# A graph layer with a mixture of experts: 24 expert steps of 256 rows and 8 of 128 instead of 32 of 256, and weights in a computed order of experts

**Trace summary.** One profiled execution on the slowest core, in us unless ns is written; L12 is line 12 of the kernel. 1 busy time (PEld: TensorE's weight loads), 2 busy tenths in 40 slices (PEclk: granted clock), 3 DMA queues, 4 the chain that ended last, 5 costly groups with the idle time before them and its releaser, 6 DMA issues. The chain is left out here.

```text
span 1229.2 us, 30360 instructions
## 1 busy us (share of the span) xinstructions
PE 985.6 (80%) x8472; PEld 841.8 (68%) x8473; DVE 839.5 (68%) x1808; ACT 669.7 (54%) x1828; POOL 683.1 (56%) x649
## 2 busy tenths in 40 slices
PE   5728888988677767867679999834999999999993
PEld 3516777777555545655568898723799899998982
DVE  5548777767776757788698887676985555555541
ACT  4526677677566656555556655420775544455440
POOL 2057777777767776766660000003888767677642
PEclk9859999999888889889889999555999999999997
DMA  5445555555555564745100000942753323333324
GB/s 158 141 123 163 149 154 160 157 158 158 151 147 153 151 186 137 198 131 140 50 2 0 1 0 1 337 140 89 223 141 57 49 43 49 50 51 49 44 31 126
DMA packets 78786, 136.70 MB, mean 111 GB/s; under 512 B 15778, under 2 KB 48748, under 8 KB 78496
## 3 DMA queue, kind: packets, MB, share of 16 engines
q0 software_dynamic: 33152, 69.83, 25.1%
q1 hardware_dynamic: 43104, 62.92, 16.1%
q10 hardware_dynamic: 2416, 2.62, 0.6%
HBM read 115.99 MB, written 22.53 MB: 113 GB/s over the span
## 5 line engine op out<-in xcount | busy, mean ns | idle before, releaser
L713 POOL DMA_INDIRECT rows<-table,src_i x384 | 377.8, 984 | 142.1 <-issue 108.8
L1083 PE MATMUL ps_sum<-wx,sel 128*128 128x264 f32 x976 | 269.2, 423 | 84.4 <-DVE wx L787 84.0
L1083 PEld LDWEIGHTS ps_sum<-wx,sel 128*128 128x128 f32 x976 | 189.7, 204 | 131.6 <-DVE wx L787 100.2
L961 ACT ACTIVATE sel<-iota_n,dst_e 128x128 f32 x488 | 155.7, 392 | 190.0 <-PE ps_sum L1083 169.7
L1264 ACT ACTIVATE e_hf<-e_ps_h,e_b 128x256 f32<-128x256 f32 x256 | 100.3, 474 | 151.0 <-PE e_ps_h L1212 150.9
L787 DVE TENSOR_TENSOR wx<-rows,ps_am 128x1024 f32<-128x1024 f32 x122 | 148.4, 1217 | 42.2 <-ACT ps_am L970 38.7
L1226 PE MATMUL e_ps_y<-w,e_hh 128*128 x1024 | 169.4, 273 | 0.0
L1212 PE MATMUL e_ps_h<-e_xh,w 128*128 128x256 bf16 x1024 | 162.0, 276 | 2.9 <-DVE e_xl L1289 2.9
L1833 POOL DMA_INDIRECT sums<-e_y,dest_i x64 | 112.4, 1756 | 71.6 <-DVE e_y L1900 57.1
L1226 PE MATMUL e_ps_y<-w,e_hl 128*128 x512 | 139.6, 273 | 0.0
L186 POOL DMA_INDIRECT xin_rows<-tokens,token_i x64 | 77.0, 1203 | 96.9 <-DVE token_i L1757 74.8
(11 more groups left out here) (368 smaller groups left out, 1888.0 us busy)
## 6 DMA issues: line engine op xcount, KB each, us to landing
dst_all<-dst_f SPq DMA_DIRECT2D x98, 256.0 KB
acc<-in_L_ffn_W_dram SPq DMA_DIRECT2D x12, 1024.0 KB, 5.6
rows<-table,src_i POOLq DMA_INDIRECT x392
w<-in_L_ffn_W_dram SPq DMA_DIRECT2D x4, 1024.0 KB, 8.4
tokens<-w SPq DMA_DIRECT2D x5, 640.0 KB, 9.7
sums<-acc SPq DMA_DIRECT2D x1, 3200.0 KB, 15.4
table<-agg SPq DMA_DIRECT2D x4, 660.0 KB, 4.3
acc<-in_x_dram SPq DMA_DIRECT2D x4, 640.0 KB, 9.5
```

Of the source, the lines that this page charges most:

```text
L713: nc.gpsimd.indirect_dma_start(rows[:, slot, j, :], None, k.table, bass.IndirectOffsetOnAxis(ap=k.src_i[:, j, g:g + 1], axis=0)).then_inc( ...
L961: m = nc.scalar.activation(sel[:, i % RING, j, :], k.iota_n[:, bass.ds(b * P, P)], ACT.Abs, scale=-1.0, bias=k.dst_e[:, j, bass.ds(g, 1)])
L1083: m = nc.tensor.matmul(ps_sum[i % 2][:], sel[:, s, j, :], wx[:, s, j, :], start=(j == 0), stop=(j == JG - 1))
```

**Timings so far.**

- time, median of 3 runs: 1227.8 us (1224.45 to 1229.77)
- profiled execution: 1231.01 us, its span 1229.2 us
- TensorE matmul busy: 985.6 us, 80% of the span
- VectorE busy: 839.5 us, 68%
- ScalarE busy: 669.7 us, 54%
- GpSimd busy: 683.1 us, 56%
- mean of one row load (L186), share gather (L1824), store (L1833) on GpSimd: 1203, 1053, 1756 ns

**Task.**

```python
def _L0_ffn_ref(x, Wr, br, ln_g, ln_b, W1, b1, W2, b2):   # D, E, H = 256, 8, 1024; TOP_K = 2
    logits = xt @ Wr + br
    probs = jax.nn.softmax(logits, axis=-1)
    top_p, top_idx = jax.lax.top_k(probs, TOP_K)
    weights = top_p / top_p.sum(axis=-1, keepdims=True)
    ...
    xe = xn[None, :, :] * ln_g[:, None, :] + ln_b[:, None, :]
    h = jax.nn.gelu(jnp.einsum('end,edh->enh', xe, W1) + b1[:, None, :], approximate=False)
    y = jnp.einsum('enh,ehd->end', h, W2) + b2[:, None, :]
    y_tok = jnp.transpose(y, (1, 0, 2))
    sel = jnp.take_along_axis(y_tok, top_idx[:, :, None], axis=1)
    out = (weights[:, :, None] * sel).sum(axis=1)

x = x + _L0_ffn_ref(_layernorm(x)[None], ...)[0]
```

**Patch.** The number of sub-blocks falls from 64 to 56 (3125 real nodes in place of 3200 padded ones; each expert's rows are rounded up to 128, not 256). Of each expert's blocks the even part goes to steps of two blocks and an odd one to a step of one block. The steps are 24 wide ones and then 8 narrow ones; the narrow ones are written out behind the loop. Experts with no wide step come last in an order computed in `route` (`order_weights`); the fetch of all weights but those of experts 0 and 1 waits for it, and TensorE finds an expert's weights by its slot in that order. Rows past node 3125 get no place. The word table has two rows (expert and slot) and is made behind the lists.

```diff
-MOE_STEPS = (NP * TOPK - EXP) // MP + EXP
-SUBS = MOE_STEPS * WIDE
+SUBS = (N * TOPK - EXP) // P + EXP
+WIDE_STEPS = (SUBS - EXP) // WIDE
+WIDE_SUBS = WIDE_STEPS * WIDE
+MOE_STEPS = WIDE_STEPS + SUBS - WIDE_SUBS
+FIXED = 2
-UNITS, AHEAD, SPARE_RAW, HEAD = 2 * EXP, 4, 3, 9
+UNITS, AHEAD, SPARE_RAW, HEAD = 2 * EXP, 2 * FIXED, 3, 9
...
 def fetch(k, a, sp, u):
...
+    if e >= FIXED:
+        e = sp.value_load(k.perm[0:1, e - FIXED:e - FIXED + 1], min_val=0, max_val=EXP - 1)
...
 def load_rows(nc, k, i):
-    for w in range(WIDE):
-        n = i * WIDE + w
+    for w in range(width_of(i)):
+        n = first_sub(i) + w
...
 def feed_forward(...):
+    def subs(i):
+        return 1 if narrow_from is not None and isinstance(i, int) and i >= narrow_from else width
+    def long(i):
+        return slice(0, subs(i) * P)
...
-                    m = nc.tensor.matmul(ps_h[q][:, b - q * half, :], w1[:, kt, b, :], xx[:, par, kt, :], start=(c == 0),
+                    m = nc.tensor.matmul(ps_h[q][:, b - q * half, long(i)], w1[:, kt, b, :], xx[:, par, kt, long(i)], start=(c == 0),
...
-        for v in range(width):
+        for v in range(subs(i)):
...
-        with pe.Fori((head - 1) // 2, (n - 2) // 2) as m:
+        looped = ((n if narrow_from is None else narrow_from) - 2) // 2
+        with pe.Fori((head - 1) // 2, looped) as m:
             steps(m * 2 + 1, 1, 2)
-        if n % 2:
-            steps(n - 2, 1, 1)
+        for i in range(2 * looped + 1, n - 1, 2):
+            steps(i, 1, min(2, n - 1 - i))
...
 def route(nc, k, a):
             sp.wait_ge(k.s_hi, SPARE_RAW)
+            sp.wait_ge(s_perm, 1)
             for u in range(AHEAD, AHEAD + SPARE_RAW):
                 fetch(k, a, sp, u)
...
-            link(nc.vector.tensor_scalar(per_e[:, 0, :], incl[:, TILES - 1, :], 1.0, float(MP - 1), ALU.max, ALU.add))
+            link(nc.vector.tensor_scalar(per_e[:, 0, :], incl[:, TILES - 1, :], float(P - 1), None, ALU.add))
...
+            nc.vector.tensor_scalar(halves[:, 0], per_ei[:], MP.bit_length() - 1, None, ALU.arith_shift_right)
+            link(nc.vector.tensor_scalar(halves[:, 1], per_ei[:], P.bit_length() - 1, 1, ALU.arith_shift_right, ALU.bitwise_and))
...
+            nc.vector.tensor_tensor(enc[:], rank[:], over_t(wide_rows[:]), ALU.is_ge)
...
+            link(nc.vector.tensor_tensor(enc[:], enc[:], over_t(split[:]), ALU.mult))
+            link(nc.vector.tensor_tensor(rank[:], rank[:], enc[:], ALU.add))
...
+            link(nc.vector.tensor_scalar(place_f[:, :, FULL], place_f[:, :, FULL], unreal[:, 0:1], None, ALU.add))
...
+            def order_weights():
+                ...
+                link(nc.vector.tensor_tensor(m, t.unsqueeze(1).to_broadcast(square), ahead.unsqueeze(2).to_broadcast(square),
+                                             ALU.is_equal))
+                link(nc.vector.tensor_tensor(m, m, ahead.unsqueeze(1).to_broadcast(square), ALU.mult))
+                link(nc.vector.tensor_reduce(have[:, FIXED:], m, AX_X, ALU.add))
+                nc.vector.tensor_copy(k.perm[:], have[:, FIXED:]).then_inc(s_perm, 1)
...
             for c in range(TILES * TOPK // CHUNK):
+                if c == 2:
+                    order_weights()
...
-            link(nc.vector.tensor_copy(k.step_word[:], word_f[:]))
...
             nc.vector.tensor_copy(k.slot_i[:], found[:, 0])
+            table = [1, MOE_STEPS, EXP - 1]
...
+            link(nc.vector.tensor_copy(k.words[:], word_f[:]))
...
 def experts(nc, k, a):
-        def ready(pe, i, second):
-            if isinstance(i, int) and i < EXP:
-                pe.wait_ge(k.s_lo, 2 * i + 1 + second)
+        def ready(pe, i, second, w):
+            if isinstance(i, int) and i < HEAD - 1:
+                pe.wait_ge(k.s_lo, w.slot * 2 + (1 + second))
+            elif isinstance(i, int) and i == HEAD - 1:
+                pe.wait_ge(k.s_lo, UNITS)
...
             def store(i):
                 pool.wait_ge(s_y2, i + 1)
                 if i >= 1:
-                    pool.wait_ge(s_store[(i - 1) % 2], 16 * WIDE * ((i - 1) // 2 + 1))
-                for w in range(WIDE):
-                    n = i * WIDE + w
+                    pool.wait_ge(s_store[(i - 1) % 2], landings(i - 1, (i - 1) % 2, 1))
+                for w in range(width_of(i)):
+                    n = first_sub(i) + w
```

More of the change, by code:

```diff
@@ L87, with __init__ @@
 class Weights:
-    def __init__(self, w1h, w1l, w2h, w2l):
-        self.w1h, self.w1l, self.w2h, self.w2l = w1h, w1l, w2h, w2l
+    def __init__(self, w1h, w1l, w2h, w2l, slot=None):
+        self.w1h, self.w1l, self.w2h, self.w2l, self.slot = w1h, w1l, w2h, w2l, slot
 class Chain:
@@ L125, in within, with width_of, first_sub, landings @@
                               skip_runtime_bounds_check_because="the words hold blocks and groups in range")
+def width_of(i):
+    return 1 if isinstance(i, int) and i >= WIDE_STEPS else WIDE
+def first_sub(i):
+    return WIDE_STEPS + i if isinstance(i, int) and i >= WIDE_STEPS else i * WIDE
+def landings(i, par, through):
+    if isinstance(i, int):
+        return 16 * sum(width_of(j) for j in range(par, i + through, 2))
+    return i * 16 - 16 * par + 16 * WIDE * through
 def cols(v):
@@ L1165, in _, with feed_forward @@
             sums(ITEMS - 1)
-def feed_forward(nc, sb, ps, sem, n, width, name, gelu, weights, b1, xin, landed, gain, words=None, head=3, ready=None):
+def feed_forward(nc, sb, ps, sem, n, width, name, gelu, weights, b1, xin, landed, gain, words=None, head=3, ready=None, narrow_from=None, slots=None):
     f = Names()
@@ L1191, in word, with slot_word @@
         return None if words is None else words(eng, i)
+    def slot_word(eng, i):
+        return None if slots is None else slots(eng, i)
+    def subs(i):
+        return 1 if narrow_from is not None and isinstance(i, int) and i >= narrow_from else width
+    def long(i):
+        return slice(0, subs(i) * P)
     def turn(pe, i, par):
@@ L1196, in turn @@
         for kt in range(KT):
-            for w in range(width):
+            for w in range(subs(i)):
                 m = nc.tensor.transpose(ps_x[:, kt, w * P:(w + 1) * P], xin[:, par, w, kt * P:(kt + 1) * P], f.ident)
@@ L1203, in up @@
         if ready is not None:
-            ready(pe, i, 0)
+            ready(pe, i, 0, w)
         for q in range(2):
@@ L1236, in steps @@
         def steps(i, par, count):
-            by_step = weights(pe, word(pe, i))
+            by_step = weights(pe, slot_word(pe, i))
             for c in range(count):
@@ L1241, in pe_program @@
         turn(pe, 0, 0)
-        up(pe, 0, 0, weights(pe, word(pe, 0))[OWN], lambda: turn(pe, 1, 1))
+        up(pe, 0, 0, weights(pe, slot_word(pe, 0))[OWN], lambda: turn(pe, 1, 1))
         for i in range(1, head, 2):
             steps(i, 1, 2)
-        with pe.Fori((head - 1) // 2, (n - 2) // 2) as m:
+        looped = ((n if narrow_from is None else narrow_from) - 2) // 2
+        with pe.Fori((head - 1) // 2, looped) as m:
             steps(m * 2 + 1, 1, 2)
-        if n % 2:
-            steps(n - 2, 1, 1)
-        by_step = weights(pe, word(pe, n - 1))
+        for i in range(2 * looped + 1, n - 1, 2):
+            steps(i, 1, min(2, n - 1 - i))
+        by_step = weights(pe, slot_word(pe, n - 1))
         up(pe, n - 1, (n - 1) % 2, by_step[OWN])
@@ L1263, in step @@
                 for b in range(half):
-                    m = nc.scalar.activation(hf[:, q, b, :], ps_h[q][:, b, :], gelu, bias=bias[:, q * half + b:q * half + b + 1])
+                    m = nc.scalar.activation(hf[:, q, b, long(i)], ps_h[q][:, b, long(i)], gelu, bias=bias[:, q * half + b:q * half + b + 1])
                 m.then_inc(s_gelu, 1)
@@ L1268, in step @@
                     after(act, f.s_down, i - 1)
-                nc.scalar.copy(hh[:, par, q * half:(q + 1) * half], hf[:, q]).then_inc(s_hhi, 1)
+                nc.scalar.copy(hh[:, par, q * half:(q + 1) * half, long(i)], hf[:, q, :, long(i)]).then_inc(s_hhi, 1)
         for i in range(head if words is not None else n):
@@ L1272, in act_program @@
         if words is not None:
-            by_pairs(act, head, n, step)
+            by_pairs(act, head, narrow_from - 1, step)
+            for i in range(narrow_from - 1, n):
+                step(i, i % 2)
     def split_x(dve, i, par, w, which=NEXT):
@@ L1278, in split_x @@
         after(dve, s_up, i * 2 - 2)
-        from_ = ps_x
+        from_ = ps_x[:, :, long(i)]
         if gain is not None:
@@ L1282, in split_x @@
             for kt in range(KT):
-                m = nc.vector.tensor_scalar(xe[:, kt, :], ps_x[:, kt, :], g[:, kt:kt + 1], b[:, kt:kt + 1], ALU.mult, ALU.add)
+                m = nc.vector.tensor_scalar(xe[:, kt, long(i)], ps_x[:, kt, long(i)], g[:, kt:kt + 1], b[:, kt:kt + 1], ALU.mult, ALU.add)
             m.then_inc(s_gained, 1)
             dve.wait_ge(s_gained, i + 1)
-            from_ = xe
-        nc.vector.tensor_copy(xh[:, par], from_[:]).then_inc(s_xhi, 1)
```

(126 more changed lines are left out.)

28 lines of the change are left out of this document (7 added, 21 removed).

**After the run.** Change in run time: -2.4%.

The changed kernel takes 1199.4 us (median of 4 runs, 1192.73 to 1204.85) beside 1228.78 us for the kernel before: 0.9762 of it, 95% interval 0.9727 to 0.9798, or 29.4 us faster. The forecast was 1187 us, between 1180 and 1199.

The account below looks back on a forecast made before the run. The prediction took the expert stage to be bound by TensorE. From 1227.8 us it took 41 for the narrow steps and 4 for the tail and added 4 for the route stage: 1187 us, between 1180 and 1199.

Parts of the forecast that it names:

- TensorE bounds the stage: Expert stage: the chain of waits holds only TensorE; a step of 256 rows is 0.44 + 5.24 + 5.24 = 10.92 us.
- Second products halve: Narrow expert steps: second products have half the matmuls, which is 2.62 us.
- First products halve too: Narrow expert steps: as many matmuls with half the columns halve too, so a narrow step costs about 5.46 us.
- The tail gives about 4 us: End of the kernel: one store in each of two pairs, one issue of 1.55 us and its gap gone from both.
- The route stage grows by 4 us: Route stage: some 20 more small VectorE operations and several of 0.4 us; shorter flag rows give back about 1 us.
- The weight transfers that wait for the order of experts: They start some 24 us later, but their conversions should still end before VectorE needs ScalarE's exponential.
- GpSimd is the risk: Narrow steps: a load, share gather and store, about 4.9 us with gaps, just under 5.46.
- the chain of gather, gelu and ordered stores: Strongest way to slower: it holds narrow steps at 10.9 us, only the longer route remains, 1232 us; slower 0.02.

**Why the prediction missed by 12 us.**

The change makes the kernel 29.4 us faster, because the last eight of 32 expert steps have half the rows, and TensorE, which bounds that stage, works on each of them for about 7.15 us instead of 10.92. With these steps computed at full width again the kernel took 1232.05 us, beside 1230.2 us for the kernel before on the same chip. It is not 41.8 us, as forecast by 1187 us, because a narrow step takes 7.15 us and not 5.46: its 48 first products are held by the instructions on TensorE's own queue that work out the addresses of an expert's weights at run time, 32 of them in a step. With 16 of the 32 taken out the step took 5.52 us and the kernel 1183.9 us (one run). With all address instructions of the narrow steps out (the weights of one fixed expert) the step took 5.52 us too, and the kernel 1188.17 us.

- *TensorE bounds the stage, a wide step is 10.92 us.* Right; the wide steps of the changed kernel are the same.
- *Second products halve, 2.62 us.* Right but for 0.2 us: 2.78 to 2.82 us, and 2.62 with the weights of one fixed expert.
- *First products halve too, 2.62 us, as the node stage shows.* This step failed. They take 2.70 us in the first narrow step and 3.39 to 4.45 us in the others, 3.84 on average and some 10 us too much over the eight. The node stage does have 48 matmuls of 128 columns at 56 ns each, but its weights lie at fixed addresses; an expert's weights do not. It was the wrong row to take the price from: same shape, another way of addressing. The path from the first turn to the end of the last but one second product fell by 339.9 - 310.6 = 29.3 us, not 41.
- *The tail gives about 4 us, an issue and its gap from each of two stores.* Near in size, 26.0 us before and 22.5 after, but not in its parts. The first of the two gave its 1.8 us. The second gave 0.9, as its store began 1.7 us after the landing that it waits for instead of 0.7. VectorE's two last operations, which the sum left out, are half as wide and gave 0.5.
- *The route stage grows by 4 us.* Right in kind, a little large: 80.2 to 82.9 us, which by luck hid 1.3 us of the miss. The weight transfers that wait for the order of experts started 24 us later against the logits, as forecast; their conversions ended at 832.6 us and ScalarE's exponential at 834.2, and VectorE came to it at 841.2.
- *GpSimd is the risk, 4.9 us of work for a step of 5.46; at the worst the chain of gather, gelu and ordered stores holds narrow steps at 10.9 us.* Neither held anything: with steps of 5.52 us TensorE ran without a gap, and in the changed kernel GpSimd waited up to 3 us for rows in the narrow steps that still gather.

The price could be read from the trace of the kernel before, by asking for all instructions of the first products' line and not only for the matmuls and weight loads. Four wide steps of the kernel before (`FUSED_REGOPS` are the address instructions; duration ns min/median/max, first and last start us):

```profile
L1212 PEldq FUSED_REGOPS  x128: 46/46/46, 1105.0 to 1141.6; - x128
L1212 PE MATMUL e_ps_h<-e_xl,w x64: 272/273/273, 1105.9 to 1143.3; 128*128 128x256 bf16 x64
```

There are 32 in a step, 32 × 46 ns = 1.5 us among 5.24 us of matmuls, and the chain of waits has no gap: hidden. By their records alone they would fit into 2.62 us too; their starts tell more. In one of the last steps of the kernel before, the 32 take 3.9 us from first to last (1170.5 to 1174.4), more than the 2.62 us that the products were to have. The same line in the node stage has no such row at all.

In the first narrow step the first products ran at 2.70 us, in the second one the first 22 or so matmuls still ran at full rate, and from the third step on hardly any: a lead that is used up. It can be read from the starts: the address instructions begin 1.6, 0.7 and 0.4 us ahead of the first weight load of these three steps, and take 4.0 to 4.2 us in each. The Trainium skill ("TensorE: Matmul & The Clock Gate", section "Architectural detail: the array is 16× 32×32, not 1× 128×128") gives TensorE's queue 64 entries; the trace agrees in so far as the queue did run ahead of TensorE, by up to 1.6 us at the start of the narrow steps, and no run here counts the entries. The same page of the Trainium skill (section "Back-to-back issue gap") has about 81 ns for each of a stream of weight load and matmul pairs at 128 columns. The third narrow step of the changed kernel comes close to that, 3.83 us / 48 = 80 ns; but with the weights of one fixed expert, and a weight load ahead of every matmul all the same, it is 2.68 us / 48 = 56 ns. Here the measurement decides for 56 ns, and the address instructions made the rest.

What stays open: why a removed address instruction gives back 0.10 us when its own record is 46 ns long. And when the first products of the steps in the loop were halved as well, only one step of each pair was slow, 3.6 us beside 2.68; the slow one is the one whose address instructions begin 0.4 us and not 1.5 us ahead, but what takes that lead was not tested. The 8 us by which the graph stage of the profiled execution is shorter than before (759.5 and 767.6 us) are not ascribed to the change, since traces of kernels with the same graph code differ by 7.4 us.

**What to carry to other kernels.**

A stage that is bound by an engine's matmuls can become bound by the instruction stream when the matmuls shrink. Before halving a size, list everything that the engine's own queue executes between two of them, register instructions too, and compare the time from the first of them to the last with the new, shorter time. Take a unit price only from a row with the same addressing as well as the same shape. In this kernel 16 address instructions in a step cost nothing and 32 cost 1.6 us in a step of 7.15.

**What the runs showed of the hardware.**

- An address worked out at run time is 46 ns in its record. With 32 of them among 48 matmuls of 128 columns a step took 7.15 us, with 16 of them 5.52, which is 0.10 us for each one removed; among matmuls of 256 columns 32 cost nothing (5.24 us).
- A weight load of 98 ns ahead of every matmul of 128 columns was hidden completely: 48 of them in 2.68 us at a granted clock of 1.00, the level of 2.4 GHz.
- The gather that starts the expert stage landed 3.3 to 3.4 us after its start in the kernel before, the changed one and the one with half of the address instructions. It took 7.0 to 7.4 us with fixed weights in the narrow steps, with halved first products in the loop and with the narrow steps at full width, though none of these edits acts ahead of it; that is 4 us of spread between runs that no edit explains.
